# Attention plus routed FFN on one core: stacked last FFN tile, prologue by blocks of 512 tokens, row transfers and expert rounding at set times

## The chip, the core and the metric

One core of a Trainium2 chip runs the kernel as one program. Its engines are TensorE (PE, with its weight loads as PEld), VectorE (DVE), ScalarE (ACT), GpSimd (POOL) and SyncE (SP, which only issues transfers here). The metric is the device time of one execution in microseconds; smaller is better.

## The reference

A layer over 2048 tokens of 256 features: the layer norm of x goes into causal attention (16 query heads, 4 key and value heads of 16 features, rotary embedding) and into an FFN with 8 routed experts of inner width 176, two for each token, and one shared expert of inner width 704 behind a sigmoid gate. Both results are added to x.

```python
xn = _layernorm(x)
x = x + _L0_attn_ref(xn, Wq, bq, Wk, bk, Wv, bv, Wo) + _L0_ffn_ref(xn, ...)
# attention, per key head: 4 query heads share k and v
p = softmax(where(causal, (q @ k.T) * D ** -0.5, min)); out = (p @ v) @ Wo
# FFN
probs = softmax(x @ gate_w.T); top_w, top_i = top_k(probs, 2); top_w /= sum(top_w)
moe = sum over the two experts e of top_w * ((silu(x @ w_gate[e]) * (x @ w_up[e])) @ w_down[e])
shared = (silu(x @ sw_gate) * (x @ sw_up)) @ sw_down
return moe + shared * sigmoid(x @ shared_gate_w)
```

## The kernel before

The whole order of work is made on the host by `plan()`. It holds one queue of steps for each kind of work, the engine of each, an estimated length (`length`, `COST`) and what each step needs; again and again it takes the step that could start first, shifted by the terms of `BIAS`. Each engine then runs its steps in that fixed order, with semaphores between the engines. FFN steps are shifted by 4000 ns times (0.9 x finished share of the FFN minus finished share of attention), score steps by 1500 ns times (finished share of the scores minus that of the exp scores) minus 200 ns, and expert rounding, scatters and the zeroing of one buffer by +700 ns.

**Prologue.** SyncE loads x in four blocks of 512 tokens, then weights, rope tables and constants; ScalarE's queue loads four of six pieces of the shared FFN weights. VectorE makes the statistics of block 0 and then of the other three together (`stats`, L1017 to L1025), subtracts the mean (L1035) and scales (L1039) for each block. TensorE transposes a block into `ps_d` (L1258), VectorE copies it out (`store_xt`, L1049), and TensorE projects q and k with a rotated twin of each, v and the router's logits (L1277 to L1289). ScalarE adds the biases (L888), VectorE applies the rope in two products (L1085) and a sum (L1091), and SyncE saves q and k. Each shared weight is kept as a rounded part (ScalarE, L898) and its remainder (GpSimd `split_low`, L809). When all logits are there, VectorE computes the routing (L1095 to L1151), and GpSimd writes each token's row to the places of its two experts in memory (`scatter`, 32 indirect transfers, L826). The expert weights are split in the same way, one expert after the other (`take_e` on ScalarE L904, `low_e` on GpSimd L815), and saved.

**Attention.** 16 blocks, one for each of 4 key heads and 4 blocks of 512 queries. Scores (L1325, with a causal mask added by L1328) fill two banks `ps_m`, from which VectorE takes row maxima (L1156). With the maxima known, the scores are made a second time, transposed (`escore`, L1345), ScalarE takes their exps (L920) into a ring of 8, GpSimd clears the causal triangle on the diagonal (`causal`, L834), and TensorE multiplies by v (L1359). Each of the two score passes has 640 units.

**FFN.** 31 chunks of 256 rows: 8 shared ones (6 tiles of 128 inner features, the last half empty) and 23 routed ones (2 tiles; the second is the last 128 of 176 features, of which 48 are new). All products are made in rounded fp32 with the remainder as a second part: per tile 4 gate and 4 up products (L1393), then tanh (ScalarE L939), a copy of up (L946), silu (VectorE L1202), their product (GpSimd `hidden` L843), its rounded part (ScalarE L952) and remainder (GpSimd `low` L848), and 3 + 3 down products (L1411, steps `down` and `rest`): rounded hidden by rounded weight, rounded by remainder, remainder by rounded. Gate and up of a tile share a bank of `ps_gu`. The shared chunks run first, the routed ones after the last `low_e` and the last scatter.

**End.** When the last routed chunk is saved, GpSimd fetches the rows of each token again (`fetch`, 32 indirect transfers, L858) into four buffers, VectorE adds them by their shares (`mix`, L1213); the attention output is transposed, projected by wo, and added to x and the FFN result (`lift` to `final`), stored as 8 transfers.

## Time and profile before

| | us |
|---|---|
| median of 3 runs | 666.43 (665.76 to 667.52) |
| the profiled execution | 666.89 |
| its span, first to last instruction | 664.0 |
| busy: PE, PEld | 575.8, 341.2 |
| busy: DVE, ACT, POOL | 505.1, 471.6, 291.1 |
| mean granted clock of TensorE | 0.955 |

Busy times are sums of recorded instructions. Those of TensorE are modelled to the end of each matmul and overlap the next one's start, so a busy TensorE need not be at its peak. The clock is a share of full speed, 2.4 GHz. A line number is that of the kernel before.

### The profile page before, as it was taken

The numbers are of one execution on the slowest core, as the hardware profiler recorded it, in microseconds if no ns is written. First come the engines' busy times: TensorE is split into PE (matmuls) and PEld (weight loads), VectorE is DVE, ScalarE is ACT, GpSimd is POOL, SyncE is SP. The second block draws the span as 40 slices with busy tenths as digits, with TensorE's granted clock in tenths as the row PEclk, the third lists the DMA queues.
The fourth block names the chain that finished last, engine by engine and source line by source line (L and its number), as shares of the span: only waits on it lengthen the run. The fifth ranks groups of instructions, "written<-read, shape, count | busy, mean of one in ns | idle before, by whom it ended". The sixth has DMA issues, their size and how long they took to land.

```text
span 664.0 us, 12087 instructions
## 1 busy us (share of the span) xinstructions
PE 575.8 (87%) x3857; PEld 341.2 (51%) x3924; DVE 505.1 (76%) x1061; ACT 471.6 (71%) x1063; POOL 291.1 (44%) x370
## 2 busy tenths in 40 slices
PE   0578599799999999999999999999999999986862
PEld 0235444365666565666655666555665566531321
DVE  8989889699989987877877777577777877864531
ACT  1664366458677777787888778878788888787871
POOL 3513567774545364243431453133332332368841
PEclk9878899799999999999999999999999999999775
DMA  8114541113334236300004553554345532323411
GB/s 264 59 56 125 210 107 41 45 47 119 114 113 129 99 114 132 143 9 1 18 9 183 190 136 112 191 191 153 109 149 194 188 100 103 108 88 113 118 54 57
DMA packets 33391, 74.56 MB, mean 112 GB/s; under 512 B 4896, under 2 KB 25120, under 8 KB 28976
## 3 DMA queue, kind: packets, MB, share of 16 engines
q1 hardware_dynamic: 29920, 65.79, 30.6%
q0 software_dynamic: 2560, 6.30, 3.1%
q10 hardware_dynamic: 848, 1.70, 0.7%
q8 instruction: 31, 0.51, 0.3%
q14 instruction: 32, 0.26, 0.1%
HBM read 48.74 MB, written 24.51 MB: 110 GB/s over the span
## 4 chain that ended last, share of the span: by engine, by line
PE 59%; DVE 19%; issue 8%; POOL 6%; ACT 5%; DMA 1%; another core or an unknown queue 0%; POOLq 0%; ACTq 0%; DVEq 0%
PE ps_m L1325 16%; PE ps_e L1345 14%; PE ps_gu L1393 12%; DVE mx L1156 9%; PE ps_d L1411 8%; PE ps_o L1359 4%; POOL x_t L858 4%; ACT prob L920 4%; PE ps_m L1328 2%; DVE y_all L1085 1%; DVE x_in L1039 1%; PE ps_m L1368 1%; DMA x_t<-scr_y,place 1%; DVE work L1202 1%; POOL y_all L865 1%
## 5 line engine op out<-in xcount | busy, mean ns | idle before, releaser
L1156 DVE TENSOR_REDUCE mx<-ps_m 128x1 f32<-128x512 f32 (+3 forms) x640 | 361.7, 605 | 74.0 <-PE ps_m L1328 33.0
L920 ACT ACTIVATE prob<-ps_e 128x512 bf16<-128x512 f32 (+3 forms) x640 | 314.8, 539 | 67.9 <-PE ps_e L1345 37.3
L1345 PE MATMUL ps_e<-qte,k_z 128*128 128x512 bf16 (+3 forms) x607 | 201.9, 358 | 17.2 <-ACT prob L920 11.6
L1325 PE MATMUL ps_m<-k_z,q_st 128*128 128x512 bf16 (+3 forms) x608 | 205.7, 355 | 7.8 <-DVE mx L1156 2.6
L843 POOL TENSOR_TENSOR work<-u_sb,work 128x256 f32<-128x256 f32 x94 | 68.0, 731 | 117.1 <-DVE work L1202 111.0
L848 POOL TENSOR_TENSOR h_lo<-work,h_hi 128x256 fp32r<-128x256 f32 x94 | 68.2, 733 | 102.5 <-ACT h_hi L952 102.4
L1325 PEld LDWEIGHTS ps_m<-k_z,q_st 128*128 128x128 bf16 x640 | 60.6, 97 | 95.9 <-DVE mx L1156 74.0
L1345 PEld LDWEIGHTS ps_e<-qte,k_z 128*128 128x128 bf16 x640 | 60.5, 97 | 88.6 <-ACT prob L920 66.5
L1393 PE MATMUL ps_gu<-x_r,ws_gu 128*128 128x256 f32 x384 | 70.6, 314 | 8.3 <-DVE owner L1151 5.2
L834 POOL TENSOR_SCALAR_AFFINE_SELECT prob<-prob 128x512 bf16<-128x512 bf16 x64 | 41.5, 651 | 71.0 <-ACT prob L920 70.8
L1359 PE MATMUL ps_o<-prob,v_all 128*32 128x512 bf16 (+3 forms) x640 | 53.7, 363 | 10.9 <-POOL prob L834 6.3
L1393 PEld LDWEIGHTS ps_gu<-x_r,ws_gu 128*128 128x128 f32 x384 | 55.9, 197 | 13.6 <-issue 10.5
L952 ACT CAST h_hi<-work 128x256 fp32r<-128x256 f32 x94 | 37.6, 414 | 33.2 <-PE ps_d L1411 21.6
L946 ACT COPY u_sb<-ps_gu 128x256 f32<-128x256 f32 x94 | 35.5, 378 | 32.0 <-PE ps_gu L1393 26.3
L1328 PE MATMUL ps_m<-mask_m,ident 128*128 128x128 bf16 x256 | 54.5, 220 | 0.8 <-DVE mx L1156 0.4
L1202 DVE SCALAR_TENSOR_TENSOR work<-work,ps_gu 128x256 f32<-128x256 f32 x94 | 38.1, 414 | 19.0 <-ACT work L939 17.9
L1393 PE MATMUL ps_gu<-x_c,we 128*128 128x256 f32 x368 | 51.8, 290 | 0.0
L1411 PE MATMUL ps_d<-ws_dn,h_hi 128*128 128x256 f32 x192 | 46.7, 329 | 1.3 <-POOL h_lo L848 1.3
L1393 PEld LDWEIGHTS ps_gu<-x_c,we 128*128 128x128 f32 x368 | 46.3, 189 | 2.5 <-issue 0.5
L1411 PE MATMUL ps_d<-we,h_hi 128*128 128x256 f32 x184 | 42.1, 318 | 0.2 <-ACT y_all L961 0.2
L1213 DVE SCALAR_TENSOR_TENSOR y_all<-x_t,share,y_all 128x256 f32<-128x256 f32 x32 | 20.8, 653 | 23.6 <-DMA x_t<-scr_y,place 23.2
L939 ACT ACTIVATE work<-ps_gu 128x256 f32<-128x256 f32 x94 | 37.6, 401 | 0.0
(133 smaller groups left out, 599.0 us busy)
## 6 DMA issues: line engine op xcount, KB each, us to landing
we<-scr_w SPq DMA_DIRECT2D x23, 1216.0 KB, 5.9
scr_w<-we SPq DMA_DIRECT2D x8, 1216.0 KB, 7.4
scr_y<-land SPq DMA_DIRECT2D x23, 256.0 KB, 6.1
land<-in_wex SPq DMA_DIRECT2D x8, 608.0 KB, 4.7
scr_s<-k_z SPq DMA_DIRECT2D x2, 1472.0 KB, 10.8
land<-scr_s SPq DMA_DIRECT2D x23, 128.0 KB, 2.1
x_in<-in_x SPq DMA_DIRECT2D x8, 256.0 KB, 3.1
out<-y_all SPq DMA_DIRECT2D x8, 256.0 KB, 2.1
```

The source lines that it names most:

```text
L834: nc.gpsimd.affine_select(out=square, in_=square, pattern=[[0, GROUP], [1, P]], compare_op=ALU.is_ge, fill=0.0, base=0, channel_multiplier ...
L843: nc.gpsimd.tensor_tensor(h_sb[:, n % 2, :], u_sb[:, n % 2, :], act_g[:, n % 2, :], ALU.mult).then_inc(h_ok, 1)
L848: nc.gpsimd.tensor_tensor(h_lo[:, n % F_RING, :], h_sb[:, n % 2, :], h_hi[:, n % F_RING, :].bitcast(F32), ALU.subtract).then_inc(lo_ok, 1)
L920: nc.scalar.activation(prob[:, n % P_RING, off:], ps_e[:, n % E_BANKS, off:], ACT.Exp, scale=SCALE).then_inc(e_exp, 1)
L1156: nc.vector.tensor_reduce(mx[:, i % TPB, h, kb:kb + 1], ps_m[:, slot % M_BANKS, 0:width(i, kb)], AX.X, ALU.max).then_inc(m_free, 1)
L1202: nc.vector.scalar_tensor_tensor(out=act_g[:, n % 2, :], in0=tanh[:, n % 2, :], scalar=1.0, in1=s_gu(gu_no[("gate", *step[1:])])[:, 0:SUB] ...
L1325: mm = pe.matmul(bank, q_st[:, g % HALF, i * P:(i + 1) * P], k_z[:, g % HALF, h, kb * BLK:kb * BLK + w], start=True, stop=kb < qb)
L1328: mm = pe.matmul(bank[:, w - P:w], ident[:, :], mask_m[:, :], start=False, stop=True)
L1345: mm = pe.matmul(ps_e[:, n % E_BANKS, off:], k_z[:, BLOCKS[b][0] % HALF, h, j * P:(j + 1) * P], qte[:, b % QTE_RING, off:], start=True, st ...
L1359: mm = pe.matmul(ps_o[ROW * h:ROW * (h + 1), off:], v_all[:, j, BLOCKS[b][0], :], prob[:, nth[("exp", b, j, h)] % P_RING, off:], start=(j ...
L1393: mm = pe.matmul(ps_gu[:, slot, g, :], w_gate_up(c, which, k, g, t), x_of(c, k), start=(k == 0 and which == 0), stop=(k == KT - 1 and whic ...
L1411: mm = pe.matmul(ps_d[:, m, :], hp[:, n % F_RING, tokens], w_down(c, which, t), start=(t == 0 and m == 0 and i == 0), stop=(t == tiles_of( ...
```

## The change

The last tile of a chunk has 64 rows of gate and 64 rows of up in one stationary tile (zeros behind the last feature), so one product makes both; a routed chunk's last tile holds only its 48 new features. Its gate step takes the first half of the input features, its up step the second. The hidden rows stay at 64; their remainder is written by GpSimd into the lower 64 rows of the rounded tile, and the down weights stand there twice, so two products do what three did. GpSimd waits for its own preceding result before such a remainder and for the remainder itself behind it (`settled`). An expert's weights grow from 1216 to 1280 columns.

In the prologue statistics, root, mean subtraction (now ScalarE, `sub`) and scaling go by blocks of 512 tokens, the remainders of the shared weights are made by VectorE, all six pieces have landing places of their own and are loaded from SyncE's queue, ahead of the tables and the small constants; the transposes use `ps_o`'s bank, the rope makes both products in one instruction, the tables lie by blocks, and ScalarE loads its root table before the first statistics. In the plan, scatters are held to 80 us + 4 us for each, expert rounding steps to 120 us + 1.5 us for each, and the terms of `BIAS` and some costs are other ones. The diff, cut to its core:

```diff
-I_LAST = I - P
-E_GU, E_DN = KT * 2 * I, IT * HID
+LAST_ROWS = 64
+WS_COLS, WE_COLS = (2 * (ST - 1) + 1) * P, (2 * (IT - 1) + 1) * P
+E_GU, E_DN = KT * WE_COLS, IT * HID
...
+def is_last(c, t):
+    return t == tiles_of(c) - 1
+def rows_of(c, t):
+    return LAST_ROWS if is_last(c, t) else P
...
-BIAS = {"later": 700, "shared": 0, "ffn": 4000, "ffn_late": 0, "lead": 0.9, "score": 1500, "score_first": 200, "early": 0}
+BIAS = {"later": 300, "shared": 0, "ffn": 2000, "ffn_late": -400, "lead": 1.0, "score": 3000, "score_first": 400, "early": 300}
...
+    elif kind in ROUNDED and is_last(*step[1:]):
+        ns = 2 * 118
...
-SHARES_PORT = ("stats", "norm", "rope")
+NOT_BEFORE = {"scatter": (80000.0, 4000.0), "low_e": (120000.0, 1500.0)}
+SHARES_PORT = ("norm", "rope")
+X_LANDS, WEIGHTS_LAND = (5000.0, 800.0), (9500.0, 1400.0)
...
-        "stats": ("dve", [("stats", g) for g in range(2)]), "root": ("act", [("root", g) for g in range(2)]),
+        "stats": ("dve", [("stats", b) for b in tokens]), "root": ("act", [("root", b) for b in tokens]),
+        "sub": ("act", [("sub", b) for b in tokens]),
...
-        "split_low": ("pool", [("split_low", n) for n in range(PIECES_GU + PIECES_DN)]),
-        "raw_s": ("sp", [("raw_s", n) for n in range(LANDINGS, PIECES_GU + PIECES_DN)]),
+        "split_low": ("dve", [("split_low", n) for n in range(PIECES_GU + PIECES_DN)]),
...
-            if step == ("stats", 1):
-                ready = 7000.0
-            if kind == "split" and n < LANDINGS:
-                ready = 12000.0 + 1000 * n
+            if kind == "stats":
+                ready = X_LANDS[0] + X_LANDS[1] * n
+            if kind == "split":
+                ready = WEIGHTS_LAND[0] + WEIGHTS_LAND[1] * n
...
+            if kind in NOT_BEFORE:
+                ready = max(ready, NOT_BEFORE[kind][0] + NOT_BEFORE[kind][1] * n)
...
-        landing = [flat_work[:, 0:piece], flat_work[:, piece:2 * piece], land[:, 0:piece], land[:, piece:2 * piece]]
+        flat_o = o_all[:, 0:8, :].rearrange("p n c -> p (n c)").bitcast(F32)
+        flat_qte = qte[:, :, :].rearrange("p r t -> p (r t)").bitcast(F32)
+        landing = [flat_work[:, 0:piece_gu], flat_work[:, 3 * SUB:3 * SUB + piece_gu],
+                   land[:, 0:piece_gu], land[:, 3 * SUB:3 * SUB + piece_gu],
...
+            tile = 2 * t if is_last(c, t) else g * (tiles_of(c) - 1) + t
             if c < SHARED:
-                return ws_gu[which][:, k, g, t, :]
-            first_col = (k * 2 + g) * I + t * I_LAST
-            return we[c % 2][:, which, first_col:first_col + P]
+                return ws_gu[which][:, k, tile * P:(tile + 1) * P]
...
-            sp.dma_start(x_in[:, 0:TPB, :], x_tiles[:, 0:TPB, :]).then_inc(s_x[0], 16)
-            sp.dma_start(ident[:, :], a["ident"]).then_inc(s_id, 16)
-            for b in range(1, NB):
+            for b in range(NB):
                 sp.dma_start(x_in[:, TPB * b:TPB * (b + 1), :],
                              x_tiles[:, TPB * b:TPB * (b + 1), :]).then_inc(s_x[b], 16)
...
+            for n in range(PIECES_GU):
+                sp.dma_start(landing[n], piece_of(a["wgu"], a["wdn"], n)).then_inc(s_ws[n], 16)
             sp.dma_start(cos_sin, a["tables"]).then_inc(s_tab, 16)
-            sp.dma_start(mask_m[:, :], a["mask_m"]).then_inc(s_const, 16)
-            sp.dma_start(ident_f[:, :], a["ident_f"]).then_inc(s_const, 16)
-            sp.dma_start(const[:, :], a["const"].partition_broadcast(P)).then_inc(s_rank, 16)
-            sp.dma_start(ranks[:, :], a["ranks"]).then_inc(s_rank, 16)
+            for n in range(PIECES_GU, PIECES_GU + PIECES_DN):
+                sp.dma_start(landing[n], piece_of(a["wgu"], a["wdn"], n)).then_inc(s_ws[n], 16)
             sp.wait_ge(s_kz, 1)
+            sp.wait_ge(s_zero, 1)
             for h in range(GROUP):
                 sp.dma_start(k_z[ROW * h + NEG_ROW:ROW * h + NEG_ROW + 2, 0, h, :], a["ones"])\
                     .then_inc(s_ones[0], 16)
+            sp.dma_start(mask_m[:, :], a["mask_m"]).then_inc(s_const, 16)
+            sp.dma_start(ident_f[:, :], a["ident_f"]).then_inc(s_const, 16)
+            sp.dma_start(wo[:, :, :], a["wo"].rearrange("(k p) n -> p k n", p=P)).then_inc(s_const, 16)
+            sp.dma_start(const[:, :], a["const"].partition_broadcast(P)).then_inc(s_rank, 16)
+            sp.dma_start(ranks[:, :], a["ranks"]).then_inc(s_rank, 16)
             for step in steps:
-                if step[0] == "raw_s":
-                    n = step[1]
-                    sp.wait_ge(s_split_low, n - 2 + 1)
...
+            def settled(step):
+                if step[0] in ("low", "hidden", "causal"):
+                    after(pool, {"low": lo_ok, "hidden": h_ok, "causal": causal_ok}[step[0]], step)
+                if step[0] == "low_e":
+                    after(pool, s_low_e, step)
+                if step[0] == "zero":
+                    pool.wait_ge(s_zero, 3)
+            computing = [s for s in steps if s[0] in ("low", "hidden", "causal", "low_e", "zero")]
+            before_low = {s: computing[n - 1] for n, s in enumerate(computing) if s[0] == "low"}
...
-                if step[0] == "split_low":
-                    n = step[1]
-                    pool.wait_ge(s_split, n + 1)
-                    nc.gpsimd.tensor_tensor(part(1, n), landed(n), part(0, n).bitcast(F32),
-                                            ALU.subtract).then_inc(s_split_low, 1)
...
+                    if is_last(*step[1:]):
+                        settled(before_low[step])
+                        rows = slice(0, LAST_ROWS)
+                        nc.gpsimd.tensor_tensor(h_hi[LAST_ROWS:P, n % F_RING, :], h_sb[rows, n % 2, :],
+                                                h_hi[rows, n % F_RING, :].bitcast(F32), ALU.subtract).then_inc(lo_ok, 1)
+                        settled(step)
+                    else:
+                        nc.gpsimd.tensor_tensor(h_lo[:, n % F_RING, :], h_sb[:, n % 2, :],
+                                                h_hi[:, n % F_RING, :].bitcast(F32), ALU.subtract).then_inc(lo_ok, 1)
...
-            act.wait_ge(s_x[NB - 1], 16)
-            for n in range(LANDINGS):
-                act.dma_start(landed(n), piece_of(a["wgu"], a["wdn"], n)).then_inc(s_ws[n], 16)
-            act.dma_start(wo[:, :, :], a["wo"].rearrange("(k p) n -> p k n", p=P)).then_inc(s_const, 16)
+            act.wait_ge(s_warm, 1)
+            nc.scalar.activation(warm[:, :], warm[:, :], ACT.Sqrt)
             for step in steps:
...
+                if step[0] == "sub":
+                    b = step[1]
+                    after(act, s_stats, ("stats", b))
+                    for n in range(TPB * b, TPB * (b + 1)):
+                        last = nc.scalar.activation(x_in[:, n, :], x_in[:, n, :], ACT.Identity,
+                                                    bias=mean_neg[:, n:n + 1])
+                    last.then_inc(s_sub, 1)
...
+                    rows, made = slice(0, rows_of(*step[1:])), s_gu(gu_no[("gate", *step[1:])])
+                    up = made[LAST_ROWS:P, 0:SUB] if is_last(*step[1:]) else made[:, SUB:2 * SUB]
+                    nc.scalar.copy(u_sb[rows, n % 2, :], up).then_inc(u_ok, 1)
...
-                        if c == 0:
-                            after(act, s_rope, ("rope", NB - 1, KINDS - 1))
+                        if c < NB:
+                            after(act, s_rope, ("rope", c, KINDS - 1))
...
-                    tiles = range(TPB * b, TPB * (b + 1))
-                    if b < 2:
-                        group = GROUPS[b]
-                        after(dve, s_root, ("root", b))
-                        after(dve, s_stats, ("stats", b))
-                        link(nc.vector.reciprocal(rstd[:, group], std_b[:, group]))
-                    for n in tiles:
-                        last = nc.vector.tensor_scalar(x_in[:, n, :], x_in[:, n, :], mean_f[:, n:n + 1], None,
-                                                       ALU.subtract)
-                    link(last)
-                    for n in tiles:
+                    tiles = slice(TPB * b, TPB * (b + 1))
+                    after(dve, s_root, ("root", b))
+                    link(nc.vector.reciprocal(rstd[:, tiles], std_b[:, tiles]))
+                    after(dve, s_sub, ("sub", b))
+                    for n in range(tiles.start, tiles.stop):
                         last = nc.vector.tensor_scalar(x_in[:, n, :], x_in[:, n, :], rstd[:, n:n + 1], None, ALU.mult)
                     last.then_inc(s_norm, 1)
                     if b == 0:
@@ -1043,11 +1085,16 @@
                         link(nc.vector.tensor_copy(w_r[:, :, 0, :], w_rf[:, :, :]))
...
+                if step[0] == "split_low":
+                    n = step[1]
+                    after(dve, s_split, ("split", n))
+                    nc.vector.tensor_tensor(part(1, n), landing[n], part(0, n).bitcast(F32),
+                                            ALU.subtract).then_inc(s_split_low, 1)
...
-                    for rot in range(2):
-                        last = nc.vector.tensor_tensor(qk_ev[0:rows, m % 2, rot, :], qk_ev[0:rows, m % 2, rot, :],
-                                                       cos_sin[0:rows, rot, b * BLK:(b + 1) * BLK], ALU.mult)
-                    link(last)
+                    both = qk_ev[0:rows, m % 2, :, :]
+                    link(nc.vector.tensor_tensor(both, both, cos_sin[0:rows, b, :, :], ALU.mult))
...
+                    half = (g,) if is_last(c, t) else range(KT)
+                    made = ps_gu[:, slot, 0 if is_last(c, t) else g, :]
+                    for k in half:
                         for which in range(2):
-                            mm = pe.matmul(ps_gu[:, slot, g, :], w_gate_up(c, which, k, g, t), x_of(c, k),
-                                           start=(k == 0 and which == 0), stop=(k == KT - 1 and which == 1))
+                            mm = pe.matmul(made, w_gate_up(c, which, k, g, t), x_of(c, k),
+                                           start=(k == 0 and which == 0), stop=(k == KT - 1 and which == 1),
+                                           skip_group_check=is_last(c, t))
...
+                    products = ((h_hi, 0), (h_hi, 1)) if is_last(c, t) else ((h_hi, 0), (h_hi, 1), (h_lo, 0))
+                    for i, (hp, which) in enumerate(products):
                         mm = pe.matmul(ps_d[:, m, :], hp[:, n % F_RING, tokens], w_down(c, which, t),
-                                       start=(t == 0 and m == 0 and i == 0), stop=(t == tiles_of(c) - 1 and i == 2),
+                                       start=(t == 0 and m == 0 and i == 0), stop=(is_last(c, t) and i == 1),
                                        skip_group_check=True)
                     if m == 1:
                         mm.then_inc(dn_done, 1)
```

## Rows read from the trace of the kernel before

**Rows 1.** Stages: window, length; busy us of PE, PEld, DVE, ACT, POOL; clock, DMA, GB/s:

```profile
0.00:58.00 58.00, 29.88 (x180) 15.12 (x183) 51.25 (x158) 28.22 (x42) 16.50 (x15) 0.91 0.37 117
...
306.00:582.00 276.00, 266.58 (x1900) 164.19 (x1935) 206.24 (x411) 223.77 (x525) 92.78 (x134) 1.00 0.39 128
582.00:632.00 50.00, 37.23 (x201) 13.80 (x204) 26.15 (x49) 41.64 (x85) 38.87 (x41) 0.90 0.37 112
632.00:664.00 32.00, 15.45 (x95) 7.68 (x96) 5.98 (x12) 13.62 (x32) 8.83 (x12) 0.65 0.14 49
```

**Rows 2.** Chain that ended last, 306 to 582 us, its shares by line:

```profile
by line: PE ps_m L1325 19.2%; PE ps_e L1345 18.9%; PE ps_gu L1393 14.5%; PE ps_d L1411 13.4%; DVE mx L1156 7.3%; PE ps_o L1359 6.3%; ACT prob L920 5.5%; issue 4.8%; PE ps_m L1328 2.5%; PE ps_gu L1376 1.5%; PE ps_m L1368 1.5%; another core o
```

**Rows 3.** Waits from 306 to 582 us: total us, times, longest us:

```profile
PEld ps_m L1325 <- DVE mx L1156: 28.4, 97, 0.7
...
PEld ps_e L1345 <- ACT prob L920: 25.7, 85, 0.8
...
POOL work L843 <- POOL h_lo L848: 1.0, 6, 0.2
```

**Rows 4.** Single pieces of the chain: start us, length us, what:

```profile
363.75 1.90 PE ps_gu L1393 x16
...
379.71 1.43 PE ps_gu L1393 x12
...
462.14 0.70 DVE mx L1156
```

**Rows 5.** Groups of instructions over the span: busy us, mean ns, idle before:

```profile
L920 ACT ACTIVATE prob<-ps_e 128x512 bf16<-128x512 f32 (+3 forms) x640 | 314.8, 539 | 67.9 <-PE ps_e L1345 37.3 <-PE ps_o L1359 24.7 <-remote 1.1
...
L939 ACT ACTIVATE work<-ps_gu 128x256 f32<-128x256 f32 x94 | 37.6, 401 | 0.0
...
L1085 DVE TENSOR_TENSOR y_all<-y_all 128x512 bf16<-128x512 bf16 (+1 forms) x24 | 11.9, 534 | 1.6 <-ACT y_all L888 1.6
...
L1039 DVE TENSOR_SCALAR x_in<-x_in,rstd 128x256 bf16<-128x256 bf16 x16 | 8.2, 571 | 0.1
...
L1035 DVE TENSOR_SCALAR x_in<-x_in,mean_f 128x256 bf16<-128x256 bf16 x16 | 4.4, 338 | 0.1
```

**Rows 6.** Instructions in order of time: start us, length us, engine, line:

```profile
13.87 0.87 DVE L1039 TENSOR_SCALAR x_in<-x_in,rstd 128x256 bf16<-128x256 bf16 x4
...
16.12 3.99 DVE L1039 TENSOR_SCALAR x_in<-x_in,rstd 128x256 bf16<-128x256 bf16 x4
...
16.38 3.65 POOL L809 TENSOR_TENSOR ws_gu<-work,ws_gu 128x768 fp32r<-128x768 f32 x2 [10.68 <-ACT ws_gu L898]
...
47.48 0.74 DVE L1085 TENSOR_TENSOR y_all<-y_all 128x512 bf16<-128x512 bf16 x2
...
656.18 0.69 DVE L1226 TENSOR_TENSOR y_all<-y_all,x_in 128x512 f32<-128x512 f32 x1
```

**Rows 7.** The first 20 us, columns as in the first group:

```profile
0.00:20.00 20.00, 1.01 (x8) 0.78 (x8) 17.88 (x61) 4.19 (x6) 8.65 (x11) 1.00 0.69 224
```

**Rows 8.** All scatters: ns min/median/max, first and last start us:

```profile
L826 POOL DMA_INDIRECT scr_s<-x_in,place x32: 955/959/1161, 84.5 to 142.6; - x32
```

**Rows 9.** In order of time, around a mask at 124 us and at 442 us:

```profile
123.89 0.65 POOL L834 TENSOR_SCALAR_AFFINE_SELECT prob<-prob 128x512 bf16<-128x512 bf16 x1
...
124.65 0.62 PE L1359 MATMUL ps_o<-prob,v_all 128*32 128x512 bf16 x4 [3.91 <-issue]
...
125.84 1.29 DVE L1156 TENSOR_REDUCE mx<-ps_m 128x1 f32<-128x512 f32 x2 [4.69 <-PE ps_m L1325]
...
126.66 0.63 PE L1325 MATMUL ps_m<-k_z,q_st 128*128 128x512 bf16 x1
...
442.59 0.39 PE L1325 MATMUL ps_m<-k_z,q_st 128*128 128x512 bf16 x1
```

**Rows 10.** Maxima (L1156), then exps (L920) after 582 us: busy us (instructions):

```profile
582.00:664.00 82.00, 3.68 (x7) 0.80 0.28 87
...
582.00:664.00 82.00, 46.41 (x100) 0.80 0.28 87
```

More of the change, by code:

```diff
@@ L308, in needs @@
             stored = [("vstore", j // TPB)]
[L309 removed]
+            return of("exp", GROUP * n + GROUP - 1) + masked + (of("out", b - 1) if j == 0 else []) + stored + \
+                [("store_xt", NB - 1)]
         if kind == "out":
@@ L1355, in _ @@
                         after(pe, o_copied, ("out", b - 1))
+                    if j == 0 and not b:
+                        after(pe, s_xt, ("store_xt", NB - 1))
                     if BLOCKS[b][0] == 0:
```

146 lines of the change are left out of this document (76 added, 70 removed).

## The prediction

> **What bounds the kernel now.** I read the busy time by stage first [rows 1], then the chain of work that ended last in the routed stage [rows 2], the waits of that stage [rows 3], the FFN's products and the maxima as single pieces [rows 4], and last the two ends of the kernel [rows 5 to 10]. The stages show three regimes. Up to 58 us VectorE is the bound: it is busy for 51.25 us, TensorE for 29.88. From 306 to 582 us TensorE's records fill 266.58 of 276 us at a granted clock of 1.00, with VectorE at 75% and ScalarE at 81%. After 582 us, when the last expert product is done, the attention that is left runs on ScalarE (41.64 of 50 us) beside the 32 row fetches on GpSimd.
>
> In the routed stage TensorE is not alone. Its lines hold 19.2 + 18.9 + 14.5 + 13.4 + 6.3 + 2.5 + 1.5 + 1.5 = 77.8% of the chain, VectorE's maxima and ScalarE's exps 12.8% [rows 2]. The other side of the same: TensorE's weight loads wait 28.4 us for a max and 25.7 us for an exp [rows 3]. It is a lock-step of three engines in which TensorE is late about four times in five. The Trainium skill (Trainium Kernel Development and Optimization, Performance Expectations) warns that matmul busy time is a poor measure, since matmuls are pipelined, and wants the weight loads' share instead. Here that is 164.19 of 276 us, so by that rule TensorE would be far from full and a saving on it worth less; that is the first rival below.
>
> **Part 1, the last FFN tile.** Of 31 chunks (8 shared, 23 routed) each has one last tile. Its gate and up products go from 4 + 4 to 2 + 2, its down and rest products from 3 + 3 to 2 + 2. That is 6 fewer in a chunk, 186 of 1316. A run of 16 takes 1.90 us and one of 12 1.43 us, so 0.118 to 0.119 us each at full clock [rows 4]; 186 x 0.118 = 21.9 us. The upper end is all of it. The lower end: TensorE can fill two score banks ahead, and a max over 512 columns holds VectorE for 0.70 us [rows 4], so an FFN run below 1.4 us can hide behind two of them. The runs of a down and rest pair (6 products, 0.71 us) are then free already and only gate and up count: 124 x 0.118 = 14.6 us, times the chain's 0.78 = 11 us. I take 21.9 x 0.78 = **-17 us**, since the chain's share is the row nearest to the question.
>
> The other instructions of a last tile keep their number and columns (64 partitions instead of 128), so I change nothing for them. New are two waits of GpSimd on its own results around each last low part. Where GpSimd waits for its own result now it loses 1.0 us in 6 times, 0.17 us each [rows 3], so 62 x 0.17 = 10.5 us over 500 us. Behind it stand the hidden, low and causal steps; the engine is busy only 92.78 of 276 us in that stage [rows 1]. Cost nothing; without that cover up to 10 us. An expert's tiles grow from 1216 to 1280 columns: its load, rounding and saving get 5% longer under the same cover.
>
> **Part 2, the prologue.** On VectorE [rows 5, 6]: the mean subtraction (4.4 us) goes to ScalarE. The scaling (8.2 us) stays, but four scalings take 3.99 us where GpSimd computes remainders of the shared weights beside them, and 0.87 us undisturbed. These remainders move to VectorE, so the scaling falls to 4 x 0.87 = 3.5 us. The rope products are 24 in 11.9 us; an undisturbed pair takes 0.74 us, and as 12 merged ones I take 12 x 0.74 = 8.9 us. What comes in: six remainders of 704 or 768 columns. The nearest row is an addition of two 512-column fp32 tensors on VectorE, 0.69 us, so about 0.9 us each, 5.4 us. Statistics by four blocks instead of two add some eight small operations, 1 us with their waits. Sum: -4.4 - 4.7 - 3.0 + 5.4 + 1 = -5.7 us of work where VectorE is busy nine tenths. ScalarE receives 16 subtractions of 256 columns; the nearest row is its 256-column tanh, 0.40 us [rows 5], so at most 6.4 us, where it has 29.8 of 58 us idle [rows 1].
>
> Moved on the queues: four shared-weight loads and wo go from ScalarE's queue to SyncE's, the loads ahead of the rope tables, and the constants go behind the "ones", which wait now for GpSimd's first memset too. The list before SyncE's first save becomes a few issues longer, some 3 us, and ends well ahead of that save. The transfers are the risk. By their shapes x, wqkv, the four pieces and the tables are about 3.9 MB, and the first 20 us move 224 GB/s [rows 7], so the tables land at 17 to 18 us and the last two pieces near 21 us. If rope or a remainder stands in VectorE's order ahead of its data, the engine waits 2 to 4 us with all else behind it. So **-5 us**, bounds -10 (the blocks also start earlier, and the head start counts in full) and +2.
>
> **Part 3, row scatters and expert rounding at set times.** The scatters run now as soon as they can, 32 of 0.96 us from 84.5 to 142.6 us [rows 8]. At 123.89 us a causal mask stands behind a row of them on GpSimd: the values product waits 3.91 us and VectorE 4.69 us [rows 9], and TensorE comes back at the lower clock, 0.63 us for a score that takes 0.39 us otherwise [rows 9]. With one scatter in 4 us no more than one or two stand ahead of a mask. That stall goes: **-5 us**. Bounds: 0 (another engine has the stall next, say the shared products that follow) and -8 (the slow products behind it count too). The scatters then end near 204 us or later, the expert rounding, due from 120 us on, a few tens of us after that at most. Both stand ahead only of the routed stage, which starts at 306 us. Cost nothing; if the rounding ended after the shared chunks, the routed stage would wait for the difference.
>
> **Part 4, the planner's balance.** The place of an FFN step is shifted by 4000 x (0.9 f - a) ns now and by 2000 x (f - a) - 400 ns then, with f and a the planned shares of FFN and attention. That settles where the shift is near zero: now f = a / 0.9, then f = a + 0.2. Scores lead exps by 200/1500 = 0.133 now and 400/3000 = 0.133 then. The trace bears the rule out: at 582 us, f = 1, 7 of the 640 maxima and 100 of the 640 exps are left [rows 10], so 99% and 84% are done, mean 0.92 against the planned 0.90, lead 0.15. So in the changed kernel the FFN should end with about 13% of the maxima and 27% of the exps left. 12% of attention moves from the mixed stage to the tail. Mixed, a whole attention costs (500 us - 1316 x 0.118 us) / 0.91 = 379 us between 82 and 582 us, so 12% frees 45 us. In the tail 12% of the exps' 314.8 us [rows 5] is 38 us, at ScalarE's 83% share there [rows 1] 45 us. **0 us** net; bounds -8 (ScalarE without gaps) and +10 (share 70%, the fetches in the way). The tail from the end of the FFN to the end should be about 82 + 45 = 127 us.
>
> **Sum.** The profiled execution's span is 664.0 us; 664.0 - 17 - 5 - 5 + 0 = 637 us. Around the span lie 666.89 - 664.0 = 2.9 us, and the median of the runs is 0.46 us under the profiled one: 639.4, so **639 us**.
>
> **Rivals.** First, TensorE is not what the middle waits for. For it: the 54 us of its weight loads' waits [rows 3]. Against it: 77.8% of the chain. Then only the longest runs count, half of the lower end, -6 us instead of -17: 650 us, chance 0.16.
>
> Second, all terms come near their good ends: 664 - 21.9 - 9 - 8 - 7 + 2.4 = 620 us, chance 0.14.
>
> Third, the longer tail without FFN products drops TensorE to 1.2 GHz. For it: after 632 us, where TensorE is busy 15.45 of 32 us, the granted clock is 0.65; against it: 0.90 at 37.23 of 50 us [rows 1]. If the 45 us that are added ran at the lower level, their 77 scores and 77 exp scores would each take 0.24 us more (0.63 against 0.39 us [rows 9]), 37 us, of which the idle quarter of TensorE takes 12: +25 us, 664 us, chance 0.06. The Trainium skill (TensorE: Matmul & The Clock Gate, Part 1) says that the throttled state is the default and activity releases it, which is this rival's rule; the trace agrees at both ends of the kernel.
>
> Fourth, slower: the fetches and the mixes block each other. A fetch waits for the mix four before it. The mixes find VectorE free now (3.68 us of maxima left [rows 10]), but then 13% of the maxima, 83 of up to 0.70 us, stand in VectorE's order between them, and causal masks stand behind the fetches on GpSimd. For it: GpSimd is busy 38.87 of 50 us there [rows 1]. Against it: a max delays a mix by 0.70 us only. It decides from a fetch period of about 4.2 us, where 32 fetches and 22 us of end exceed the tail of 127 us by 28; at 4.6 us the time is 680 us, chance 0.06.
>
> **How the numbers follow.** Forecast 0.58 at 639, rivals 0.16, 0.14, 0.06 and 0.06. The range leaves out the third and fourth rival and the rim of the second: 616 to 657 us. About 0.3%, 2 us, is what a measurement of this kernel can tell from no change. Faster by more 0.91 (forecast, first, second, half of the third), within 0.03, slower 0.06.
>
> **What would show it.** FFN products 1130 instead of 1316. Scalings of four at 0.9 us throughout, and the routing over some 5 us sooner. No wait above 2 us behind a causal mask between 82 and 145 us. The last expert product near 510 us with about 85 us of exps behind it, and the fetches not slower than now. I am wrong if VectorE or ScalarE pass 90% in the routed stage (first rival), if the tail is longer than 140 us (third or fourth), or if VectorE sits waiting for weights before 25 us.

## The result and the profile after

The changed kernel takes 637.86 us (median; 636.60 to 638.89) where the kernel before, run beside it, takes 666.97 us: a ratio of 0.9565, 95% interval 0.9543 to 0.9586, 29 us less. The forecast was 639 us. The sum is right; the experiments below show that of its four terms only the tile's holds in every order in which it was measured, and that two errors of the others cancel.

The stages of the changed kernel's profiled execution (637.90 us, span 635.9), columns as in [rows 1]:

```profile
0.00:58.00 58.00, 34.49 (x236) 22.63 (x240) 49.45 (x152) 37.08 (x74) 14.26 (x20) 1.00 0.33 110
58.00:82.00 24.00, 20.18 (x144) 13.71 (x146) 19.75 (x58) 16.33 (x43) 13.19 (x15) 1.00 0.47 180
...
273.00:522.00 249.00, 239.36 (x1657) 140.36 (x1686) 197.54 (x391) 214.23 (x502) 85.73 (x124) 1.00 0.46 148
522.00:572.00 50.00, 38.25 (x226) 13.60 (x229) 40.53 (x87) 37.62 (x73) 33.27 (x36) 1.00 0.31 90
572.00:604.00 32.00, 26.43 (x158) 10.81 (x158) 10.39 (x26) 26.93 (x54) 7.74 (x9) 0.89 0.15 50
604.00:636.00 32.00, 17.23 (x99) 8.15 (x98) 3.68 (x9) 15.43 (x36) 8.51 (x11) 0.67 0.10 34
```

The routed stage is 249 us instead of 276, with the same three engines in lock-step (ScalarE 86%, VectorE 79%). The first 58 us hold 236 matmuls of all kinds instead of 180, at a granted clock of 1.00 instead of 0.91 [rows 1]. That 1.00 holds only from about 25 us on: the transposes of x before that take 0.31 us each, and the same form takes 0.22 us for the last of them and later, for a causal mask (ns min/median/max). ```profile
L1306 PE MATMUL ps_o<-ident,x_in x32: 219/311/314, 15.4 to 26.3; 128*128 128x128 bf16 x32
...
L1376 PE MATMUL ps_m<-mask_m,ident x256: 217/219/314, 31.6 to 581.0; 128*128 128x128 bf16 x128
```

The chain and the two largest waits of TensorE's weight loads between 273 and 522 us, beside [rows 2, 3]:

```profile
by line: PE ps_m L1373 21.2%; PE ps_e L1393 20.7%; PE ps_gu L1446 12.9%; PE ps_d L1466 11.1%; PE ps_o L1409 6.8%; ACT prob L962 6.6%; issue 6.2%; DVE mx L1201 5.8%; PE ps_m L1376 2.3%; PE ps_gu L1426 1.8%; PE ps_m L1418 1.3%; ACT work L982 
...
PEld ps_e L1393 <- ACT prob L962: 29.8, 103, 0.9
PEld ps_m L1373 <- DVE mx L1201: 27.7, 92, 0.7
```

TensorE keeps about 78% of the chain. The FFN's products now start at 28.7 us (56.9 before) and end at 521.2 us (581.4 before). Lines by product, ns min/median/max, first and last start; the counts of all six groups of FFN products sum to 352 + 276 + 192 + 184 + 80 + 46 = 1130:

```profile
L1446 PE MATMUL ps_gu<-x_r,ws_gu x352: 276/282/562, 28.7 to 243.9; 128*128 128x256 f32 x176
L1446 PE MATMUL ps_gu<-x_c,we x276: 278/282/472, 272.8 to 510.9; 128*128 128x256 f32 x138
...
L1466 PE MATMUL ps_d<-we,h_hi x184: 274/282/471, 280.3 to 521.2; 128*128 128x256 f32 x184
...
L852 POOL DMA_INDIRECT scr_s<-x_in,place x32: 954/1007/1162, 88.1 to 218.4; - x32
```

The last row is the held scatters: spread over 130 us instead of 58 [rows 8].

### The profile page after: what moved, and what is told of

It is laid out like the page before. It is cut to its first block, busy times and chain, and to the rows that moved or that the text cites. A ratio compares the mean times of both kernels' runs of the same rounds, so it can differ in the third digit from the quotient of the medians.

```text
span 635.9 us, 11788 instructions
## 1 busy us (share of the span) xinstructions
PE 555.0 (87%) x3673; PEld 321.1 (50%) x3738; DVE 489.3 (77%) x1050; ACT 481.7 (76%) x1082; POOL 282.0 (44%) x364
## 4 chain that ended last, share of the span: by engine, by line
PE 56%; DVE 16%; ACT 9%; issue 9%; POOL 5%; DMA 3%; POOLq 0%; ACTq 0%; SPq 0%; DVEq 0%
PE ps_m L1373 15%; PE ps_e L1393 14%; PE ps_gu L1446 9%; PE ps_d L1466 7%; DVE mx L1201 7%; ACT prob L962 6%; PE ps_o L1409 4%; POOL x_t L893 2%; DMA x_t<-scr_y,place 2%; PE ps_m L1376 2%; PE ps_gu L1325 2%; DVE work L1250 1%; DMA land<-scr_s 1%; PE ps_m L1418 1%; POOL we L841 1%
## 5 line engine op out<-in xcount | busy, mean ns | idle before, releaser
L1201 DVE TENSOR_REDUCE mx<-ps_m 128x1 f32<-128x512 f32 (+3 forms) x640 | 362.6, 605 | 62.0 <-PE ps_m L1376 27.5
L962 ACT ACTIVATE prob<-ps_e 128x512 bf16<-128x512 f32 (+3 forms) x640 | 314.5, 537 | 47.0 <-PE ps_e L1393 21.1
L1373 PE MATMUL ps_m<-k_z,q_st 128*128 128x512 bf16 (+3 forms) x608 | 206.4, 353 | 15.7 <-DVE mx L1201 9.8
L1393 PE MATMUL ps_e<-qte,k_z 128*128 128x512 bf16 (+3 forms) x609 | 204.9, 355 | 16.9 <-ACT prob L962 11.0
L870 POOL TENSOR_TENSOR work<-u_sb,work 128x256 f32<-128x256 f32 x94 | 67.8, 728 | 150.8 <-DVE work L1250 145.1
L1373 PEld LDWEIGHTS ps_m<-k_z,q_st 128*128 128x128 bf16 x640 | 60.5, 96 | 101.0 <-DVE mx L1201 76.0
L1393 PEld LDWEIGHTS ps_e<-qte,k_z 128*128 128x128 bf16 x640 | 60.5, 97 | 92.5 <-ACT prob L962 72.3
L1446 PE MATMUL ps_gu<-x_r,ws_gu 128*128 128x256 f32 x352 | 66.3, 313 | 5.1 <-DVE owner L1196 2.9
L883 POOL TENSOR_TENSOR h_lo<-work,h_hi 128x256 fp32r<-128x256 f32 x63 | 46.3, 738 | 50.2 <-ACT h_hi L998 49.7
L991 ACT COPY u_sb<-ps_gu 128x256 f32<-128x256 f32 x94 | 34.9, 371 | 32.6 <-PE ps_gu L1446 24.5
L998 ACT CAST h_hi<-work 128x256 fp32r<-128x256 f32 x94 | 37.5, 408 | 26.1 <-PE ps_d L1466 12.9
L1446 PEld LDWEIGHTS ps_gu<-x_r,ws_gu 128*128 128x128 f32 x352 | 51.3, 194 | 10.0 <-issue 7.0
L1376 PE MATMUL ps_m<-mask_m,ident 128*128 128x128 bf16 x256 | 54.9, 220 | 0.6 <-issue 0.4
L1409 PE MATMUL ps_o<-prob,v_all 128*32 128x512 bf16 (+3 forms) x640 | 53.2, 358 | 2.0 <-POOL prob L860 1.7
L1250 DVE SCALAR_TENSOR_TENSOR work<-work,ps_gu 128x256 f32<-128x256 f32 x94 | 39.5, 429 | 10.7 <-ACT work L982 10.0
L1466 PE MATMUL ps_d<-ws_dn,h_hi 128*128 128x256 f32 x192 | 46.8, 329 | 0.9 <-POOL h_lo L883 0.5
L1466 PE MATMUL ps_d<-we,h_hi 128*128 128x256 f32 x184 | 42.0, 323 | 0.7 <-POOL h_lo L883 0.7
L1446 PE MATMUL ps_gu<-x_c,we 128*128 128x256 f32 x276 | 39.9, 293 | 0.0
L893 POOL DMA_INDIRECT x_t<-scr_y,place x32 | 30.5, 953 | 15.1 <-issue 7.2
L1446 PEld LDWEIGHTS ps_gu<-x_c,we 128*128 128x128 f32 x276 | 35.3, 190 | 1.5 <-issue 0.2
L982 ACT ACTIVATE work<-ps_gu 128x256 f32<-128x256 f32 x94 | 35.5, 386 | 0.6
```

The lines of the kernel that those rows point to most:

```text
L870: nc.gpsimd.tensor_tensor(h_sb[rows, n % 2, :], u_sb[rows, n % 2, :], act_g[rows, n % 2, :], ALU.mult).then_inc(h_ok, 1)
L883: nc.gpsimd.tensor_tensor(h_lo[:, n % F_RING, :], h_sb[:, n % 2, :], h_hi[:, n % F_RING, :].bitcast(F32), ALU.subtract).then_inc(lo_ok, 1)
L893: pool.indirect_dma_start(y_got[:, i % Y_RING, :], None, scr_y[:, :], bass.IndirectOffsetOnAxis(ap=place[:, s, n:n + 1], axis=0))\
L962: nc.scalar.activation(prob[:, n % P_RING, off:], ps_e[:, n % E_BANKS, off:], ACT.Exp, scale=SCALE).then_inc(e_exp, 1)
L1201: nc.vector.tensor_reduce(mx[:, i % TPB, h, kb:kb + 1], ps_m[:, slot % M_BANKS, 0:width(i, kb)], AX.X, ALU.max).then_inc(m_free, 1)
L1250: nc.vector.scalar_tensor_tensor(out=act_g[rows, n % 2, :], in0=tanh[rows, n % 2, :], scalar=1.0, in1=s_gu(gu_no[("gate", *step[1:])])[row ...
```

## Experiments

Each kernel ran beside the kernel before, whose medians there lie between 667.1 and 668.2 us. The intervals of the ratios are 0.2 to 0.4% wide to either side, so a difference of two experiments carries some 3 us.

**Products back.** The last tile's 186 products are issued again.

```
+ if is_last(c, t):
+     mm = pe.matmul(ps_gu[:, slot, 1, :], w_gate_up(c, which, k, g, t), x_of(c, k), start=False, ...)
...
- products = ((h_hi, 0), (h_hi, 1)) if is_last(c, t) else ...
+ products = ((h_hi, 0), (h_hi, 1), (h_hi, 1)) if is_last(c, t) else ...
```

> The changed kernel in its own order, but each last FFN tile issues its 186 removed products again: the gate/up ones a second time into the half of PSUM that nothing reads, the down ones once more on the first part in place of the second (so the weight's remainder counts twice for those 16 tokens). It prices the first term alone. Theory (TensorE bounds the routed stage): 186 x 0.118 us x 0.78 = 17 us come back, 655 us, between 649 and 660, and products that show near 1316. Rival (TensorE is not the bound, the scores and their maxima are): 6 us or less come back, 644 us or less, with the FFN's last product still within 5 us of 521 us. Half-way finding: the routed stage of the changed kernel already idles TensorE some 4%, so a part of the 22 us may fit into the gaps.

650.66 us, ratio 0.9755 (0.9717 to 0.9794): the tile is worth 12.8 us here, 58% of 186 x 0.118 us. That is above what the rival gave and within the theory's 649 to 660, at its low end. The trace shows the 1316 products; the last one starts at 533.7 instead of 521.2 us, and the rest from there to the end is as long as before (114.5 and 114.7 us), so all of the cost falls before the end of the FFN.

**Old balance.**

```
-BIAS = {"later": 300, "shared": 0, "ffn": 2000, "ffn_late": -400, "lead": 1.0, "score": 3000, ...}
+BIAS = {"later": 700, "shared": 0, "ffn": 4000, "ffn_late": 0, "lead": 0.9, "score": 1500, ...}
```

> The changed kernel with the five changed weights of the order (later, ffn, ffn_late, lead, score, score_first, early) set back to the old ones; products, prologue and held times stay. It prices the balance alone. Theory (term of 0): within 638 +- 4 us; a tail that is shorter by what the FFN ends later. Rival (the balance is itself a cause of the gain, since a tail of 114 us keeps VectorE and ScalarE less pressed in the routed stage): slower by 8 us or more, 646 us or above. Other end of the bound: faster by up to 8 us, if the tail of 114 us is worth less than the time it was bought with.

646.33 us, ratio 0.9678 (0.9639 to 0.9717): 8.5 us slower, so the balance is not worth zero. The first FFN product starts at 53.5 us instead of 28.7, the last at 576.9 us. The stretches 30 to 58 and 58 to 82 us, first of this kernel, then of the changed one:

```profile
30.00:58.00 28.00, 24.11 (x125) 14.29 (x128) 22.36 (x59) 13.38 (x26) 3.51 (x1) 0.70 0.21 69
58.00:82.00 24.00, 15.95 (x96) 12.36 (x97) 18.28 (x63) 10.63 (x27) 10.12 (x14) 0.86 0.45 162
```

```profile
30.00:58.00 28.00, 24.04 (x167) 15.86 (x170) 23.50 (x60) 15.70 (x36) 9.24 (x12) 1.00 0.11 35
58.00:82.00 24.00, 20.18 (x144) 13.71 (x146) 19.75 (x58) 16.33 (x43) 13.19 (x15) 1.00 0.47 180
```

With the same busy time from 30 to 58 us TensorE runs 125 matmuls of all kinds at a granted clock of 0.70 against 167 at 1.00: in the old balance it runs part of the time at the lower of its two levels (1.2 and 2.4 GHz), where each matmul is busy for longer. Just before that it waits 1.94 us for ScalarE; in the changed kernel 16 FFN products stand there:

```profile
31.19 1.49 PE L1325 MATMUL ps_gu<-x_t,y_all 128*128 128x512 bf16 x3 [1.94 <-ACT y_all L930]
```

```profile
28.68 2.14 PE L1446 MATMUL ps_gu<-x_r,ws_gu 128*128 128x256 f32 x16 [0.70 <-DVE v_all L1106]
```

Whether the FFN products keep the clock up is not shown. The kernel of the last experiment below (prologue and tile) has no FFN product before 50.4 us either and nearly the same gap, yet the full clock from 30 to 58 us:

```profile
31.02 0.95 PE L1325 MATMUL ps_gu<-x_t,y_all 128*128 128x512 bf16 x3 [1.76 <-ACT y_all L930]
...
30.00:58.00 28.00, 21.84 (x150) 13.22 (x153) 25.97 (x69) 15.83 (x33) 6.44 (x5) 1.00 0.31 110
```

By 82 us the old balance has 90 FFN products done and 23 maxima, the new one 147 and 28. The 57 products are 6.7 us at 0.118 us. That this makes most of the 8.5 us is an estimate: the new weights also move 59 maxima and 72 exps behind the end of the FFN, and no run separates the two.

**No hold.**

```
-NOT_BEFORE = {"scatter": (80000.0, 4000.0), "low_e": (120000.0, 1500.0)}
+NOT_BEFORE = {}
```

> The changed kernel without the two held start times: row transfers and expert rounding go as early as their inputs allow; all else stays. Theory (term of -5): 643 us, between 638 and 646, and the wait of several us behind a causal mask on GpSimd between 82 and 145 us comes back. Rival (the hold costs as much as it gives: with it the last expert rounding ended at 250.3 us, the loads of the routed tokens waited for its buffer, and TensorE had no FFN product from 252 to 272.8 us): within 3 us of 638 or faster, the first routed product starting 10 us or more before 272.8 us.

652.89 us, ratio 0.9787 (0.9752 to 0.9822): the hold is worth 15.0 us, three times its term. The stall is of another kind than forecast: no long wait behind a causal mask comes back. GpSimd's steps around 110 us:

```profile
109.07 0.72 POOL L870 TENSOR_TENSOR work<-u_sb,work 128x256 f32<-128x256 f32 x1 [0.17 <-POOL h_hi L879]
109.95 1.01 POOL L852 DMA_INDIRECT scr_s<-x_in,place  x1 [0.16 <-issue]
111.26 0.96 POOL L852 DMA_INDIRECT scr_s<-x_in,place  x1 [0.30 <-issue]
...
121.36 0.96 POOL L852 DMA_INDIRECT scr_s<-x_in,place  x1 [0.30 <-issue]
122.34 1.41 POOL L883 TENSOR_TENSOR h_lo<-work,h_hi 128x256 fp32r<-128x256 f32 x2
```

Ten scatters in a row, 1.26 us from one start to the next, hold GpSimd for 12.4 us, and behind them stands not a causal mask but the FFN's own low part. ScalarE's copies wait for the FFN's hidden step 7 times between 82 and 200 us, first without a hold, then in the changed kernel:

```profile
ACT u_sb L991 <- POOL work L870: 14.0, 7, 5.0
```

```profile
ACT u_sb L991 <- POOL work L870: 5.3, 5, 1.9
```

These rows account for 8.7 us of waiting. That such waits make up the whole 15 us is argued from them and not shown.

**Hold alone**, put into the kernel before (only `NOT_BEFORE` and the two lines that read it).

> The kernel before, with nothing of the change but the two held start times. Taking them out of the changed kernel cost 15 us where the forecast had 5 for them. Theory A (5 us is what the stall behind the causal mask is worth in the old order; the other 10 us need the FFN to start early): 662 us, 660 to 664. Theory B (the hold is worth 15 us in any order, since 32 transfers of 0.96 us in one block keep GpSimd from the FFN's own steps): 652 us. Rival (in the old order the hold is hidden anyway): 667 us.

662.57 us, ratio 0.9928 (0.9906 to 0.9950): 5 us, the forecast's term, theory A. The stall that I read in [rows 9] is gone: from 84 to 145 us VectorE's longest wait for a score is 0.4 us instead of 4.7, and the granted clock from 82 to 140 us is 0.98 instead of 0.91. So it was worth about what I put on it. With the FFN moved forward the stage from 82 to 140 us holds 201 FFN products in the changed kernel against 83 before, and 16 hidden steps on GpSimd against 6 that a block of scatters can delay; there the same hold gives 15. Between the two lie the other pairs of runs below: 10.7 us with the prologue, 7.9 us with prologue and tile.

**One hold of the two.** The scatters alone held, then the expert rounding alone.

```
NOT_BEFORE = {"scatter": (80000.0, 4000.0)}
NOT_BEFORE = {"low_e": (120000.0, 1500.0)}
```

> The changed kernel with the hold on the row transfers kept and the one on the expert rounding taken away. Theory A (the block of 32 transfers on GpSimd, 88.6 to 153.2 us without a hold, is what costs the 15 us): 638 to 641 us. Theory B (the rounding is): 650 to 654 us. Rival (the hold on the rounding costs, as TensorE has no FFN product between 266.5 and 272.8 us and the rounding ends at 250.3 us): 633 to 636 us, first routed product before 268 us.

> The changed kernel with the hold on the expert rounding kept and the one on the row transfers taken away. Theory A (the transfers carry the 15 us): 650 to 654 us. Theory B (the rounding carries them): 638 to 641 us. If both this and the run beside it come out near 645 us, each carries a part.

643.46 and 644.00 us (ratios 0.9637 and 0.9645). Neither theory holds: as the second expectation left open, each carries a part. Either hold alone brings some 9 of the 15 us, so the two overlap. Both keep a block of work off GpSimd, which would explain the overlap; no run shows that it does.

**Rounding from 100 us** instead of 120.

```
+NOT_BEFORE = {"scatter": (80000.0, 4000.0), "low_e": (100000.0, 1500.0)}
```

> The changed kernel with the hold on the expert rounding eased from 120 to 100 us. Without any such hold the first routed product came at 255.7 instead of 272.8 us, yet the whole took 5.6 us more. Theory A (the hold should be as short as keeps the rounding out of the first 100 us; the gap of 20 us in FFN products costs something): 633 to 636 us, first routed product near 260 us. Theory B (the gap costs nothing, since scores and exponentials fill it; TensorE stayed busy 26.3 of 29 us there): within 2 us of 638. Other end: the rounding still collides with the FFN on GpSimd: 640 to 643 us.

639.47 us, ratio 0.9578 (0.9554 to 0.9603): the same, theory B, though the first routed product comes at 259.2 instead of 272.8 us. So the later start of the routed products costs nothing that this measures.

**Prologue alone**: products back, old balance, no hold, the last tile's planned cost as before.

> Of the change only the prologue by blocks of 512 tokens is left: products put back as in the first experiment (the weight's remainder counts twice for 16 tokens of each chunk's second product), old balance weights, nothing held. Theory (term of -5): 662 us, against 667 of the kernel before. The bounds of that term give 657 (-10) to 669 (+2). Seen so far: the changed kernel's first FFN product starts at 28.7 us where the kernel before has it at 56.9 us, and 148 FFN products are done by 82 us against 92, which at 0.118 us is 6.6 us of TensorE's work brought forward; the route ends 3.5 us later, 85.3 against 81.8 us. Rival (the FFN that goes early was never what the end waits for): within 2 us of 667.

671.65 us, ratio 1.0070 (1.0047 to 1.0093): 4.7 us slower by the ratio, outside the bounds of its term. Two rows show a loss: a piece of the chain, then a wait of ScalarE in the first 90 us.

```profile
56.17 11.35 DMA land<-in_wex
```

```profile
ACT we L944 <- DMA land<-in_wex: 4.7, 1, 4.7
```

ScalarE's rounding of the first expert stands in its order before the weights have landed, with the FFN's high parts and copies behind it.

**Prologue and hold.** The kernel of the last paragraph with the hold.

```
+NOT_BEFORE = {"scatter": (80000.0, 4000.0), "low_e": (120000.0, 1500.0)}
```

> The prologue and both held start times are left of the change; products put back (the weight's remainder counts twice for 16 tokens of each chunk's second product), old balance. It asks why the prologue alone cost 4.7 us, with the hold alone at 662.6 us. Theory A (what it lost came back from rounding and transfers that go before they have to, so the hold cures it and the forecast's 5 us show): 658 us, 655 to 660. Theory B (the loss is ScalarE's wait of 4.7 us for the first expert's weights at 62.8 to 67.6 us, with the FFN's copies queued behind it; the hold doesn't touch that step): 664 to 669 us. Rival: no price of its own, within 1.5 us of 662.6. With the balance added to this, the kernel took 650.7 us (first experiment), so the balance is the difference.

660.94 us, ratio 0.9891 (0.9870 to 0.9911). 1.6 us under the hold alone, within the spread, so nearly the rival. The hold gains 10.7 us here and 5 in the kernel before, so some 6 us of what the prologue alone lost were lost by the unheld steps. Theory A is right in that, but its 5 us do not show. The ScalarE wait is still there (3.6 us); whether it is what hides them is open.

**Hold and balance, without the prologue**: the kernel before with `NOT_BEFORE` and the new `BIAS`.

> The kernel before with the held times and the new balance weights, without the new prologue and with the old last tile; its products are the 1316 of the first experiment, which had the new prologue as well and took 650.7 us. The difference is the prologue's price with the hold and the balance in place. Theory A (the prologue costs some 5 us whatever is around it, as when it stood alone): 646 us. Theory B (the prologue earns in this setting, since FFN products can start at 28.7 us only with it and the balance together): 655 us or more, first FFN product after 45 us. Rival: the same within 2 us.

677.41 us, ratio 1.0150 (1.0133 to 1.0167), 15 us slower than the hold alone and 26.7 us slower than the first experiment, which differs from it by the prologue (and by the last tile's layout, its waits on GpSimd and its planned cost). That is theory B by the time, but not by its reason: the FFN starts at 31.8 us here. What stops it for 20 us is one step on GpSimd. In order of time, first this kernel, then the changed one:

```profile
47.46 1.42 POOL L851 TENSOR_TENSOR h_lo<-work,h_hi 128x256 fp32r<-128x256 f32 x2
68.71 3.52 POOL L822 MEMSET k_z<- 128x4096 f32 x1 [19.83 <-DVE o_all L1094]
72.36 0.74 POOL L846 TENSOR_TENSOR work<-u_sb,work 128x256 f32<-128x256 f32 x1
```

```profile
65.18 0.80 POOL L883 TENSOR_TENSOR h_lo<-work,h_hi 128x256 fp32r<-128x256 f32 x1 [3.54 <-ACT h_hi L998]
66.33 3.52 POOL L845 MEMSET k_z<- 128x4096 f32 x1 [0.34 <-DVE o_all L1136]
```

The memset of the key buffer waits for the last rope product and stands ahead of the FFN's hidden steps: GpSimd does nothing for 19.8 us. Between 48 and 68 us 13 FFN products run, against 63 in the first experiment. In the kernel before the same wait (22 us) held up no FFN step: its first FFN product starts at 56.9 us, and its first hidden step, at 61.91 us, waits for VectorE last. By 82 us this kernel has 15 maxima done, the first experiment 28, but 141 FFN products against 148: TensorE and VectorE had other work meanwhile. At the end of the FFN, 9 us later than in the first experiment, 78 maxima are left against 59, and the tail is 130 us instead of 115. So the stop of the FFN is shown, and that it costs the greater part of the 26.7 us is not.

**Remainders on GpSimd again**, in the changed kernel.

```
-"split_low": ("dve", ...)     +"split_low": ("pool", ...)
-nc.vector.tensor_tensor(part(1, n), landing[n], part(0, n).bitcast(F32), ALU.subtract)
+nc.gpsimd.tensor_tensor(part(1, n), landing[n], part(0, n).bitcast(F32), ALU.subtract)
```

The planned length of a remainder goes from 850 to 1800 ns with it, so the order is planned anew.

> The changed kernel with one piece of its prologue undone: the six weight remainders are made by GpSimd again, not by VectorE. With the hold and the balance in place the new prologue was worth 26.7 us; this asks how much of it is this one move. Theory A (FFN products before 30 us need remainders at 0.9 us each; by GpSimd, 3.65 us for a piece in the kernel before, the first product waits and the early FFN is lost): 645 to 655 us, first FFN product after 35 us. Theory B (statistics, scalings and rope by block carry it): within 3 us of 638. Rival (the six remainders take 5.4 us from VectorE in the first 30 us, so giving them away pays): 633 us or less, the route ending before 82 us.

657.81 us, ratio 0.9863 (0.9831 to 0.9894): 20 us for one move, more than any theory gave. My reason in theory A was wrong: the first FFN product comes sooner, at 26.7 us, and a remainder takes GpSimd 1.7 to 1.8 us (the 3.65 us that I took for one are two [rows 6]). VectorE's scalings and GpSimd's remainders, then the memset; last, four scalings of the changed kernel:

```profile
14.46 2.35 DVE L1086 TENSOR_SCALAR x_in<-x_in,rstd 128x256 bf16<-128x256 bf16 x4
17.23 5.15 DVE L1086 TENSOR_SCALAR x_in<-x_in,rstd 128x256 bf16<-128x256 bf16 x4
...
14.67 1.67 POOL L840 TENSOR_TENSOR ws_gu<-work,ws_gu 128x704 fp32r<-128x704 f32 x1 [0.70 <-ACT ws_gu L945]
17.04 3.30 POOL L840 TENSOR_TENSOR ws_gu<-land,ws_gu 128x704 fp32r<-128x704 f32 x2 [0.70 <-ACT ws_gu L945]
20.30 1.80 POOL L840 TENSOR_TENSOR ws_dn<-o_all,ws_dn 128x768 fp32r<-128x768 f32 x1
...
67.20 3.51 POOL L850 MEMSET k_z<- 128x4096 f32 x1 [14.73 <-DVE o_all L1136]
```

```profile
14.39 0.87 DVE L1081 TENSOR_SCALAR x_in<-x_in,rstd 128x256 bf16<-128x256 bf16 x4
```

Four scalings take 2.35 us beside one remainder, 5.15 us beside three, and 0.87 us in the changed kernel. The Trainium skill (Trainium Architecture — The Big Picture, What this means for kernel authors) calls the port that VectorE and GpSimd share an exclusive lock; these rows agree. That is some 6 us more of VectorE, and the order then puts the memset 14.7 us too early, as without the prologue. By 82 us it has 108 products and 16 maxima done, against 147 and 28, and the granted clock from 58 to 82 us is 0.65 against 1.00. Which of these makes the 20 us is not shown.

**Prologue and tile**: old balance, no hold.

> Prologue and last tile are left of the change; old balance, nothing held. Against the prologue alone (671.7 us) it prices the tile in the old order. Theory A (the tile is the one part whose price is its own, 12.8 us as in the changed kernel, near the forecast's 17): 657 to 661 us. Theory B (its price too hangs on the order, as the prologue's and the balance's do): above 664 or below 655 us.

654.19 us, ratio 0.9804 (0.9777 to 0.9831). Against the prologue alone the tile is worth 17.5 us in the old order, near the forecast's 17; in the new order 12.8. The time lies below theory A's range and just inside theory B's (below 655 us), so the tile's price seems to hang on the order too; the difference of 4.7 us is little more than the 3 us that two experiments carry. The plan counts the shorter tile in this kernel and not in the prologue alone, while the first experiment keeps one plan for both.

## Why the prediction was right, point by point

Prices of each part by what stands around it, in us, differences of the medians above (the prologue alone and the hold alone by their ratios to the kernel before):

| part | forecast | alone, in the old order | within the changed kernel |
|---|---|---|---|
| tile | -17 | -17.5 (added to the prologue) | -12.8 |
| prologue | -5 | +4.7 | -26.7 (without the tile) |
| hold | -5 | -5 | -15.0 |
| balance | 0 | +14.8 (on the hold) | -8.5 |

One path through them is +4.7, -17.5, -7.9 (hold) and -8.5, together -29; the forecast had -5, -17, -5 and 0, together -27. Two errors of about 9 us, the prologue's and the balance's, cancel, and that they do is luck: nothing in the forecast ties them together.

**Part 1 held.** 186 products fewer, 11 to 21.9 us forecast, 12.8 to 17.5 measured. The chain's share of 0.78 met the measured factor in the old order (0.80); in the new one it is 0.58, though TensorE keeps 78% of the chain there. So the share gives the right order of size and not the number. The first rival (-6 us) falls, and with it the rule of the Trainium skill (Trainium Kernel Development and Optimization, Performance Expectations) as I applied it: the weight loads fill 56% of the routed stage after, as 59% before, and a product less was still worth 58 to 80% of its time.

**Part 2 failed as a term.** Its pieces are as forecast: scalings of four at 0.87 to 0.90 us, merged rope products 0.72 us, remainders 0.89 to 0.95 us, and VectorE never waits for weights before 25 us. The step that failed is from work saved to time saved: "where VectorE is busy nine tenths" I took its seconds as the kernel's, and alone the prologue costs 4.7 us. The routing ends at 85.3 instead of 81.8 us, not 5 us sooner, and the first transpose starts at 15.4 us instead of 14.9, since all four blocks' statistics run first. The subtractions take 0.49 us each on ScalarE (0.40 estimated), under the cover named. What the prologue gives seems to be that FFN products can run between the projections without GpSimd in the way; with the old balance and the hold it gives 1.6 us, with the new balance 26.7. That only such a balance collects it follows from these two; the reason is read from the traces and not tested by itself.

**Part 3 failed in size.** The stall that I priced is worth the 5 us (hold alone). I bounded it at 8 by the old order, where one causal mask stood behind the scatters, and did not ask what part 4 would put there. The wait before the routed stage that I named is there, and costs nothing (rounding from 100 us): the last shared gate and up product starts at 243.9 us, the last shared down product at 266.5 and the first routed product at 272.8. (Two of the expectations above put the gap at 252 and at 266.5 us; all FFN products counted, 266.5 is right.) No wait above 2 us stands behind a mask, as forecast.

**Part 4 failed at one end.** I followed the new rule to the end of the FFN: 510 us forecast, 521.2 measured, tail 127 forecast, 114.7 measured, with 59 maxima (9%) and 144 exps (22%) left, not 13 and 27%. These rows count them, maxima first:

```profile
522.00:640.00 118.00, 32.01 (x59) 0.87 0.20 61
```

```profile
522.00:640.00 118.00, 70.59 (x144) 0.87 0.20 61
```

But a rule that lets the FFN lead by 0.2 at its end lets it lead at its start as well. I did not follow it there, to a first product at 28.7 us instead of 53.5 and to 57 more products by 82 us. The balance is worth 8.5 us and not 0; that these come from the start, and how much of them from a TensorE at the full clock from 30 to 82 us, is argued and not shown. The third rival (a slow clock in the tail) shows only after 572 us, 0.89 and 0.67, as before after 582 us [rows 1]. The fourth (the fetches) falls: they take 43 us, from 525.1 to 567.8, the old 42.

## What to carry to other kernels

Terms of a change to an ordered kernel do not add up when one of them moves where the others act: price each by the stage into which the change puts it, not by the stage in the trace of before, and follow a new rule of order to both its ends. A wait that costs nothing is free only as long as nothing needed stands behind it in its engine's order; the same 20 us of GpSimd waiting for the last rope product were free where no FFN step behind them was ready and went with 15 us lost where one was. Before work is spread or held back, count what its engine has to do in the stage that it leaves.

## What the runs showed that I had not expected

TensorE's granted clock from 30 to 58 us is 0.70 in the old balance and 1.00 in the changed kernel, at the same busy time of 24 us, in which the old balance runs 42 matmuls fewer. But a kernel with hardly more than projections and scores there (prologue and tile, FFN from 50.4 us) has 1.00 as well, so the lack of FFN products is not the whole reason. Moving six subtractions (5.5 us of VectorE's work, 10 of GpSimd's) between two engines, with the order planned anew, changed the whole by 20 us. What is open: which part of the 26.7 us of the prologue is the shared port, which the memset's place and which the clock, since no run moved one of them alone; why the clock falls in one of two kernels with the same gap and not in the other; and why the tile is worth 12.8 us in the one order and 17.5 in the other, if it is.
